# Adding the attention rows to the score tiles: one bf16 product of three stacked parts in place of an f32 product

**Profiler page.** The page is one execution under the profiler, slowest core; times in us unless marked ns, Lnnn a source line. Parts: engine busy times, 40 slices in busy tenths (PEclk is TensorE's granted clock), DMA queues, the critical chain, the costliest instruction groups (busy, mean ns, idle before and its releaser), DMA issues.

```text
span 1689.2 us, 20506 instructions
## 1 busy us (share of the span) xinstructions
PE 1038.7 (61%) x6146; PEld 681.0 (40%) x6146; DVE 1252.8 (74%) x3516; ACT 682.1 (40%) x1119; POOL 1084.0 (64%) x1056
## 2 busy tenths in 40 slices
PE   0000101857786676957785788577886787668777
PEld 0000101436443553446343644264445543544373
DVE  6895686899869986899689977897458544844472
ACT  1000001534453534544453445354456354534443
POOL 0077777777677767777777767777777777760000
PEclk9999755877788787968887778878897899788889
DMA  5143335423362326431552345221622252112000
GB/s 188 37 139 73 95 103 170 138 51 84 118 187 63 88 52 224 87 91 43 167 155 50 85 133 170 63 60 45 199 52 64 51 187 51 49 45 87 1 1 13
DMA packets 95533, 158.85 MB, mean 94 GB/s; under 512 B 20326, under 2 KB 62316, under 8 KB 95340
## 3 DMA queue, kind: packets, MB, share of 16 engines
q0 software_dynamic: 33280, 68.22, 16.9%
q1 hardware_dynamic: 62060, 88.62, 15.9%
HBM read 144.18 MB, written 12.58 MB: 93 GB/s over the span
## 4 chain that ended last, share of the span: by engine, by line
POOL 39%; DVE 26%; issue 18%; PE 9%; ACT 4%; DMA 3%; SPq 1%; POOLq 1%; DVEq 0%; ACTq 0%
POOL gath L397 38%; DVE best L847 3%; DVE score L878 3%; DVE stats L699 2%; DMA gath<-h_rows,order 2%; DVE found L799 2%; PE psA L1169 2%; DVE top L797 2%; PE psA L1237 2%; DVE tmp L858 1%; ACT hn L539 1%; DVE kinds L826 1%; PE psB L1134 1%; DVE found L782 1%; DVE xs L1015 1%
## 5 line engine op out<-in xcount | busy, mean ns | idle before, releaser
L397 POOL DMA_INDIRECT gath<-h_rows,order x976 | 1012.8, 1038 | 379.5 <-issue 300.9
L847 DVE TENSOR_REDUCE best<-gath 128x128 f32<-128x3200 f32 (+3 forms) x64 | 223.1, 3492 | 89.1 <-DMA gath<-h_rows,order 84.9
L1134 PE MATMUL psB<-ident,hn 128*128 128x128 f32 x192 | 53.3, 434 | 232.5 <-ACT hn L539 209.7
L500 ACT ACTIVATE prob<-score,negmax 128x1024 f32<-128x1024 f32 x128 | 147.1, 1149 | 121.6 <-DVE negmax L878 70.1
L1169 PE MATMUL psA<-mask,score 128*128 128x512 bf16 x768 | 170.0, 381 | 0.0
L539 ACT ACTIVATE hn<-xs,shift,root 128x128 f32<-128x128 f32 x168 | 66.9, 481 | 217.3 <-DVE shift L712 217.3
L1281 PE MATMUL psB<-prob,gz 128*128 128x512 f32 x256 | 128.8, 633 | 18.6 <-ACT gz L510 18.6
L1237 PE MATMUL psA<-gn,probT 128*128 128x128 f32 x1024 | 135.4, 291 | 0.0
L1134 PEld LDWEIGHTS psB<-ident,hn 128*128 128x128 f32 x192 | 34.4, 217 | 246.4 <-ACT hn L539 222.1
L1237 PEld LDWEIGHTS psA<-gn,probT 128*128 128x128 f32 x1024 | 130.3, 207 | 0.6
L1213 PE MATMUL psC<-exactly,before_bf 128*128 128x208 bf16 x8 | 2.3, 286 | 195.0 <-DVE exactly L814 195.0
(11 more groups left out here) (167 smaller groups left out, 2321.2 us busy)
## 6 DMA issues: line engine op xcount, KB each, us to landing
raw<-in_adj_dram SPq DMA_DIRECT2D x64, 512.0 KB, 4.2
kraw<-in_adj_dram SPq DMA_DIRECT2D x64, 512.0 KB, 5.9
gath<-h_rows,order POOLq DMA_INDIRECT x976, 2.6
h<-in_x_dram SPq DMA_DIRECT2D x8, 512.0 KB, 8.2
h_rows<-h SPq DMA_DIRECT2D x8, 512.0 KB, 3.6
xs<-in_x_dram SPq DMA_DIRECT2D x8, 512.0 KB, 4.3
hn<-agg_rows SPq DMA_DIRECT2D x8, 512.0 KB, 7.4
out_dram<-xs SPq DMA_DIRECT2D x8, 512.0 KB, 3.5
```

Source lines behind the costliest of these rows:

```text
L397: return nc.gpsimd.indirect_dma_start(out=dst, out_offset=None, in_=h0_rows[q][:, :], in_offset=bass.IndirectOffsetOnAxis(ap=order[q][:, t ...
L500: nc.scalar.activation(prob[:, t % 2, :], score[:, t % 2, :], ACT.Exp, bias=negmax[:, t:t + 1], scale=-1.0, accum_out=total[:, t:t + 1]).t ...
L847: V.tensor_reduce(out=best[:, t, :], in_=rows.rearrange("p (s c) -> p c s", c=C), axis=AX_X, op=ALU.max).then_inc(reduced, 1)
L1134: last = nc.tensor.transpose(dst[:, t * P:(t + 1) * P], src[:, t * P:(t + 1) * P], ident[:, :])
```

**Old kernel.**

- time, median of 3: 1693.34 us
- profiled execution, its own time: 1691.04 us
- its span: 1689.2 us
- VectorE (DVE) busy: 1252.8 us, 74%
- GpSimd (POOL) busy: 1084.0 us, 64%
- TensorE (PE) busy: 1038.7 us, 61%
- ScalarE (ACT) busy: 682.1 us, 40%
- chain that ended last: POOL 39%, DVE 26%, issue 18%, PE 9%, ACT 4%

**Computes.**

```python
h = jnp.maximum(_layernorm(x), 0.0)
h = jnp.einsum('bnf,fo->bno', h, W)
s1 = h @ a[:F_OUT, 0]
s2 = h @ a[F_OUT:, 0]
e = leaky_relu(s1[:, :, None] + s2[:, None, :], negative_slope=0.2)
att = jnp.where(adj > 0, e, -9e15)
att = softmax(att, axis=1)
x = x + elu(jnp.einsum('bij,bjo->bio', att, h))
```

**Change tried.** ScalarE copies the rows (`psC`) to bf16, VectorE subtracts the copy, ScalarE rounds the rest for partitions 32 to 127, VectorE subtracts again for partitions 64 to 127, and ScalarE rounds that. `row_parts` then holds the high part on partitions 0 to 31, the middle part on 32 to 63, and the low part on 64 to 127. From the third tile on one bf16 product with constant weights (1/128 and 1/256) sums the three; tiles 0 and 1 keep the f32 product. `row_parts` lies in `rowneg02`, which this attention doesn't use, and the weights in unused columns of `score_w`.

```diff
+        row_parts = rowneg02[:, 0:HALF].bitcast(BF16)
+        quarter = score_w[:, 1, P // 2:P].bitcast(BF16)
+        row_rest = probT[:, 0, :]
...
                     bend(g, 0)
+                    row_part(g, 0)
...
+            def row_part(g, k):
+                if k == 0:
+                    nc.scalar.copy(row_parts[:, :], psC[:, :]).then_inc(row_part_sb, 1)
+                    return
+                act.wait_ge(row_rest_ready, 2 * g + k)
+                if k == 1:
+                    nc.scalar.copy(row_parts[P // 4:P // 2, :], row_rest[P // 4:P // 2, :])
+                nc.scalar.copy(row_parts[P // 2:P, :], row_rest[P // 2:P, :]).then_inc(row_part_sb, 1)
...
                 projections(g, 0)
+                act.wait_ge(row_rest_ready, 2 * g + 1)
+                act.sem_inc(act_turn, 1)
                 bend(g, 1)
+                row_part(g, 1)
                 for t in range(T):
                     softmax(g, 0, t)
+                    if t == 0:
+                        row_part(g, 2)
                     if t + 2 < T:
                         bend(g, t + 2)
...
-            nc.scalar.copy(score_w_v[:, :, 1, :], turned[:, :, 1, :]).then_inc(score_w_sb, 1)
+            nc.scalar.copy(score_w_v[:, :, 1, 0:1], turned[:, :, 1, 0:1]).then_inc(score_w_sb, 1)
...
+                def row_rest_pass(n, w, a):
+                    dve.wait_ge(row_part_sb, 3 * g + n)
+                    dve.sem_inc(dve_turn, 1)
+                    V.tensor_tensor(row_rest[w, :], a[w, :], row_parts[w, :], ALU.subtract).then_inc(row_rest_ready, 1)
+
+                row_rest_pass(1, slice(0, P), psC)
                 for t in range(T):
                     masked(g, 0, t)
+                    if t == 0:
+                        row_rest_pass(2, slice(P // 2, P), row_rest)
                     if ahead:
                         for tile, n in along[6 * t:6 * t + 6]:
                             select_pass(g + 3, 1 - q, tile, n)
...
+            V.memset(quarter[0:P // 2, :], 1.0 / 128.0)
+            V.memset(quarter[P // 2:P, :], 1.0 / 256.0)
...
                 for h in range(2):
-                    nc.tensor.matmul(line[:, COLS[h]], score_w[:, 4, :], hT[:, COLS[h]], start=True, stop=False, skip_group_check=True)
+                    if t < 2:
+                        nc.tensor.matmul(line[:, COLS[h]], score_w[:, 4, :], hT[:, COLS[h]], start=True, stop=False, skip_group_check=True)
+                    else:
+                        if t == 2 and h == 0:
+                            pe.sem_inc(pe_turn, 1)
+                            pe.wait_ge(row_part_sb, 3 * g + 3)
+                        nc.tensor.matmul(line[:, COLS[h]], quarter[:, :], row_parts[:, COLS[h]], start=True, stop=False, skip_group_check=True)
```

More of the change, by code:

```diff
@@ L201, in gnn_stack @@
         bend_sb = sem("bend_sb")
+        row_part_sb = sem("row_part_sb")
+        row_rest_ready = sem("row_rest_ready")
         line_ps = sem("line_ps")
```

**Forecast.** VectorE was taken to bound the first attention in graphs 0 to 4, TensorE the tiles of graph 7. From 1693.3 us, plus 9 for the added preparation, minus 1 in graph 7, it forecast about 1701 us, range 1693 to 1708.

**Effect.** The edit cost 0.72% of the run time.

The kernel with the change takes 1703.47 us (median of five runs, 1703.22 to 1707.41), beside 1692.7 us of the kernel before in the same rounds: ratio 1.0072, 95% interval 1.0056 to 1.0088. It is slower by 11 to 12 us.

A forecast was written before the change was run, and what follows sets the result against it.

The forecast's parts named there:

- the main term: First attention of graphs 0 to 3: about 2.2 us of the later reciprocal stay in each, about 9 us in all.
- the term for the last graph: Graph 7, tiles set by TensorE: 3.7 us gained from tile 2 to 7 against a 2.6 us later start, net 1 us gained.
- TensorE has time there: First attention, graphs 0 to 4: VectorE is the bound, so f32 products (1.7 us against 0.4 bf16) free an engine with slack.
- The reciprocal 4.7 us later, of which 2.2 us stay: Behind tile 1's bend: reciprocal moves from 684.16 to about 689; waits ahead of tile 7 and for gathered rows absorb 0.4 and 2.1.
- The other side: Cheaper partial copies, VectorE catching up in waits: graphs 0 to 3 lose nothing, graph 7 gains 3 us, 1690 us; faster 0.10.

**Why the prediction was right, and where it missed.**

**Slower, by about 9 us in graphs 0 to 3, less 1 in the last graph.** Forecast 1701 us in a range of 1693 to 1708; measured 1703.47. The direction and the main term were right; the term for the last graph was not. That the total came so near is in part luck: the last graph was missed by 5 us, and the profiled execution reached graph 0 1.7 us earlier than the one before, in a stretch where kernels with the same work differ by up to 3.9 us.

**The main cause.** The preparation of the three parts stands in the queues of ScalarE and VectorE ahead of work that sets the time. VectorE waited 3.52 us for ScalarE's two partial roundings (1.04 us each) and then subtracted for 1.22 us, while selection work that was ready stood behind. With that subtraction moved behind the selection work, and nothing else changed, the kernel took 1697.17 us instead of 1703.47 (ratio to before 1.0029 instead of 1.0072). With only one copy left of the making and the cheap product kept, it took 1688.08. So the making, with the idle time that it brings to TensorE, costs about 15 us (1703.47 less 1688.08), of which the stall is about 6; no run splits the other 9. The Trainium skill, Perfetto Trace Analysis (Tensor Engine Instruction), calls ScalarE and VectorE strict FIFOs; that agrees with the 3.52 us for which ready work stood still.

**"TensorE has time there."** Right: with the making nearly gone, graphs 0 to 4 gained nothing from the shorter product (906.9 us together against 906.8 before), since VectorE's tiles and the gathers bound them.

**The reciprocal 4.7 us later, of which 2.2 us stay.** The forecast added two partial copies and a subtraction behind the bend of tile 1. The copies, put at 2.1 us (at the price of 1.12 us that it named two are 2.24), took 1.04 us each. It gave no cost to the first copy and the first subtraction, rightly for this chain: tile 0 came 0.3 to 1.7 us later, but the bend of tile 1 started 4.96 us behind ScalarE's column terms in both kernels. Tile 1 came 4.7, 5.1, 3.7 and 4.6 us later after the mask in graphs 0 to 3, tile 7 4.1, 4.4, 3.0 and 4.0. The gather waits of 1.7 to 2.1 us went to nothing, and the graphs became 2.7, 2.9, 1.4 and 2.7 us longer: 9.6 us where 9 were forecast. Graph 4, forecast to hide it all in its 4.3 us wait, lost 0.6.

**The last graph, forecast to gain 1 us.** This is the term that was mis-sized: it lost 4.0 us. Tile 1 came 2.6 us later, as forecast. The step to tile 2 then took 3.94 us instead of 2.92, as ScalarE's third rounding (1.04 us), for which the sum had no term, stands ahead of the exponential of tile 1. The steps from tile 2 to tile 7 shrank by 2.8 us, not 3.7, because TensorE had idled for 5.3 us ahead of tile 2, and its first product of the scaled rows then took 3.24 us instead of 1.94. So the tiles ended 0.8 us later. With one copy in place of the making, the steps from tile 1 to 2 and from 2 to 3 took 2.92 us each, where the changed kernel has 3.94 and 3.76. Behind the tiles the rest of the graph took 106.2 us instead of 103.0, which the sum had no term for either; whether the change brings this is not shown (last section).

**The other side,** that partial copies would be cheaper than full ones and graphs 0 to 3 would lose nothing, did not happen: ScalarE took 1.04 us on 32 or 64 partitions and 1.00 on 128 (from PSUM).

**What the product is worth** depends on who is late. With the parts made and the f32 product kept the kernel took 1722.24 us, 19 us more than with the bf16 product, in the main since TensorE, restarted late, then bounds each tile at 3.94 us; 3.9 us of it stood, in the profiles, ahead of graph 0, where the two kernels do the same. So the change does repay much of its own cost, but only a cost that it brings.

**What to carry to other kernels.**

Before shortening one engine's work, look at which engine had the idle time in that stretch; an engine with slack gains nothing, and what the exchange adds to the others counts in full once it exceeds the next wait (here 2 us for gathered rows). A hand-over back and forth between two in-order engines costs the wait as well as the work, so put the waiting instruction behind work that is ready. Operations on fewer partitions were not shorter here (1.04 us on 32 and on 64): cost a split by its passes, not by its rows.

**What the runs showed that was not expected.**

The stretch from the last reciprocal of the first attention of graph 7 to the end has the same program in all five kernels. It took 103.0 and 102.8 us in the two kernels with the f32 product, and 106.2, 106.0 and 106.2 in the three with the bf16 product. The windows view of 5 us that lie 15 us into it (length, busy time of PE, PEld, DVE, ACT, POOL, granted clock, DMA share, GB/s), before:

```profile
1601.17:1606.17 5.00, 5.00 (x25) 3.49 (x25) 0.00 (x0) 2.21 (x3) 0.00 (x0) 0.77 0.00 0
```

after:

```profile
1610.50:1615.50 5.00, 5.00 (x13) 2.87 (x13) 0.00 (x0) 1.73 (x3) 0.00 (x0) 0.50 0.01 3
```

with the parts made and the f32 product:

```profile
1631.36:1636.36 5.00, 5.00 (x25) 3.65 (x26) 0.00 (x0) 2.21 (x3) 0.00 (x0) 0.80 0.00 0
```

and with one copy and the bf16 product:

```profile
1595.87:1600.87 5.00, 5.00 (x13) 2.86 (x13) 0.00 (x0) 1.73 (x3) 0.00 (x0) 0.50 0.01 3
```

TensorE idles ahead of this stretch while the next layer is normalised, and the clock stayed at half in the bf16 kernels where it had begun to rise in the others; fewer products (13 against 25) fit in. Two further stretches behind idle time look alike. In the three kernels with the bf16 product the granted clock fell to half 6.3 to 6.5 us behind that reciprocal and stayed there for 13.7 us; in the two with the f32 product it fell 6.8 to 7.1 us behind it and stayed for 10.2. How long it stays at half differs within one kernel too: in the kernel before, the first such stretch behind this attention took 3.4 us in graphs 0, 1 and 4 and 6.8 us in graphs 2 and 3. So the split by product can be chance, as this is one profile of each kernel; that the bf16 product causes it is not shown.
